# Attention of a macaron layer: stationary half-column values, two-half scores, probabilities scaled on GpSimd, and a unit matrix turned first

## The diff under test

The scores of a head are three float16 products (high by high, high by low, low by high) over the 64 partitions on which the head lies, one head of the pair on the lower partitions and one on the upper, each into a bank of its own; the DMA copies between partition halves are gone, and the high and low parts of a projection are written by one instruction of 128 partitions, where there were two of 64. ScalarE's exponential gives the sums along with the probabilities, VectorE takes the reciprocals, and GpSimd multiplies the probabilities of a pair by them in place. The values are stationary (64 columns), the turned probabilities of 4 heads (512 columns) move, and the two key/value heads of a unit of 4 pairs go to the lower and the upper half of the output's partitions. The result has the heads already turned, so no turning of heads is left. The output product of a unit follows two units behind. Probabilities have 4 buffers and scores 3, where each had 2; three of four copies of turned probabilities are ScalarE's. The low part of wo is made during the projections. At the kernel's start TensorE turns the unit matrix 40 times and no longer waits there for the other constants.

The long runs of removed lines are left out here; they stand in the kernel above.

```diff
@@ -228,23 +233,22 @@
         qT = take(QC, 2, TB * P // 2).bitcast(F16)
-        kT = take(KVH, 2, TB * P // 2).bitcast(F16)
-        q_low = take(4, TB * P // 2).bitcast(F16)
...
...
+        kT = take(KC, 2, TB * P // 2).bitcast(F16)
+        prob = take(4, 2, 2 * P)
+        assert used[0] == 26624
+        vx = take(TB, KVH, HD)
+        prob_t0 = used[0]
+        probT = take(2, 2, 2, REP, P)
+        wo32 = arena[:, prob_t0:prob_t0 + QC * DIM].rearrange("p (c n) -> p c n", n=DIM)
+        scores = take(3, 2, 2 * P)
+        headsT = take(2, 2, REP * P // 2).bitcast(F16).rearrange("p b a (r n) -> p b a r n", n=P)
+        prob_sum = take(4, 2)
+        prob_rec = take(4, 2)
+        low = take(3, 2)
         a_mv = take(NT, 2)
         a_rstd = take(NT)
...
@@ -424,19 +420,6 @@
             sp.dma_start(kn[:, :], kn_in).then_inc(s_load, 16)
             sp.wait_ge(s_const, N_CONST)
             moe_sync(sp, moe[0])
...
             sp.wait_ge(a["res"], NT)
             moe_sync(sp, moe[1])
...
+        def attention_gpsimd(g):
+            for n in range(BATCHES * PAIRS):
+                c0 = 0 if n % PAIRS // QC else P
+                g.wait_ge(a["rec"], n + 1)
+                g.tensor_tensor(prob[:, n % 4, :, c0:2 * P], prob[:, n % 4, :, c0:2 * P],
+                                prob_rec[:, n % 4, :].unsqueeze(2).broadcast_to([P, 2, 2 * P - c0]),
+                                ALU.mult).then_inc(a["even"], 1)
         @block.gpsimd
...
         def _(g):
@@ -564,7 +555,7 @@
             fix(g.affine_select(out=dist[:, :], in_=dist[:, :], compare_op=ALU.is_ge, fill=MASKED,
                                 base=WINDOW - P, pattern=[[1, 2 * P]], channel_multiplier=-1))
             moe_gpsimd(g, moe[0])
-
+            attention_gpsimd(g)
             moe_gpsimd(g, moe[1])
...
@@ -735,8 +727,14 @@
                     turn_hidden(last - 1, GROUP - 1)
                 routed_down(last - d, GROUP - d, GROUP - d)
+        def evicted(b, n):
+            if n % REP == 0:
+                return "pt_dve", (PAIRS * b + n) // REP + 1
+            return "pt_act", (REP - 1) * (PAIRS * b // REP) + n - n // REP
         def attention_tensor(pe):
-            X, U, PJ, SC, PT, O = bank[6:8], bank[4:6], bank[0:4], bank[0:2], bank[2:4], bank[4:6]
+            X, U, PJ, PT, O, Y = bank[6:8], bank[4:6], bank[0:4], bank[4:6], bank[6], bank[7]
+            SC = (bank[0:2], bank[2:4])
             pe.wait_ge(s_rows_w, 32)
...
...
+                    for qp, kp in ((0, 0), (0, 1), (1, 0)):
+                        for hh in range(2):
+                            mine = slice(HD * hh, HD * (hh + 1))
+                            mm = pe.matmul(SC[n % 2][hh][:, c0:2 * P],
+                                           qT[mine, c, qp, t * P:(t + 1) * P],
+                                           kT[mine, c // REP, kp, (t - 1) * P + c0:(t + 1) * P],
+                                           start=(qp == kp == 0), stop=(qp == 1))
                     mm.then_inc(a["s"], 1)
                 def turn_probs(n):
-                    t = n // 16
-                    pe.wait_ge(a["p"], N + n + 1)
+                    t = n // QC
+                    pe.wait_ge(a["even"], N + n + 1)
                     if n >= 2:
-                        pe.wait_ge(a["pt_act" if n % 2 == 0 else "pt_dve"], (N + n) // 2)
+                        name, count = evicted(b, n - 2)
+                        pe.wait_ge(a[name], count)
                     for hh in range(2):
                         for kt in range(0 if t else 1, 2):
                             mm = pe.transpose(PT[n % 2][:, (2 * hh + kt) * P:(2 * hh + kt + 1) * P],
-                                              prob[:, n % 2, hh, kt * P:(kt + 1) * P], ident[:, :])
+                                              prob[:, n % 4, hh, kt * P:(kt + 1) * P], ident[:, :])
                     mm.then_inc(a["pt"], 1)
...
+                def values(u, kt):
...
+                    t, j = u // KC, u % KC
+                    first = 0 if t else 1
+                    if kt == first:
+                        for n in (REP * u, REP * u + REP - 1):
+                            name, count = evicted(b, n)
+                            pe.wait_ge(a[name], count)
+                        if u == 0:
+                            pe.wait_ge(a["pj_act"], 2 * (b + 1))
+                            pe.wait_ge(a["pj_dve"], 2 * (b + 1))
+                        else:
+                            pe.wait_ge(a["h_lo"], U0 + u)
                     for hh in range(2):
...
+                        mm = pe.matmul(O[HD * hh:HD * (hh + 1), :], vx[:, t - 1 + kt, 2 * j + hh, :],
+                                       probT[:, u % 2, kt, hh].rearrange("p r q -> p (r q)"),
+                                       start=(kt == first), stop=(kt == 1))
+                    if kt == 1:
+                        mm.then_inc(a["pv"], 1)
+                def out_step(u, r):
+                    t, j = u // KC, u % KC
+                    if r == 0:
+                        if b == 0 and t == 0:
+                            pe.wait_ge(a["wolo"], j + 1)
+                        if j == 0 and t > 0:
                             pe.wait_ge(a["res"], TB * b + t)
...
+                        pe.wait_ge(a["h_lo"], U0 + u + 1)
+                    for hp, wp in ((0, 0), (0, 1), (1, 0)):
+                        mm = pe.matmul(Y[:, 0:DIM], headsT[:, u % 2, hp, r, :],
+                                       wo[:, wp, REP * j + r, :],
+                                       start=(j == 0 and r == 0 and hp == wp == 0),
+                                       stop=(j == KC - 1 and r == REP - 1 and hp == 1))
+                    if r == REP - 1:
                         mm.then_inc(a["y"], 1)
...
+                for n in range(4):
+                    score(n)
+                for n in range(PAIRS):
+                    u, r = n // REP, n % REP
+                    turn_probs(n)
+                    if n + 4 < PAIRS:
+                        score(n + 4)
+                    if u >= 2:
+                        out_step(u - 2, r)
+                    if u >= 1 and r == 1 and u > KC:
+                        values(u - 1, 0)
+                    if u >= 1 and r == 2:
+                        values(u - 1, 1)
+                for r in range(REP):
+                    out_step(UNITS - 2, r)
+                for kt in range(2):
+                    values(UNITS - 1, kt)
+                for r in range(REP):
+                    out_step(UNITS - 1, r)
                 pe.wait_ge(a["res"], TB * (b + 1))
...
@@ -1084,50 +1071,52 @@
                 act.wait_ge(moe[0].x, NT)
                 for i in range(KC + QC):
                     act.wait_ge(a["pj"], 24 * b + i + 3)
...
+                    if i < KC:
+                        dst, w = kT[:, i, 0], kn[:, i:i + 1]
+                    else:
+                        dst, w = qT[:, i - KC, 0], qn[:, i - KC:i - KC + 1]
+                    nc.scalar.activation(dst, PJ[(i + 2) % 4][:, :], ACT.Copy, scale=w
+                                         ).then_inc(a["hi"], 1)
                 values_out(2)
-                N = PAIRS * b
+                N, U0 = PAIRS * b, UNITS * b
                 def exps(n):
-                    c0 = 0 if n // 16 else P
-                    if n >= 2:
-                        act.wait_ge(a["pt"], N + n - 1)
+                    c0 = 0 if n // QC else P
+                    if N + n >= 4:
+                        act.wait_ge(a["pt"], N + n - 3)
                     for hh in range(2):
                         act.wait_ge(a["low"], 2 * (N + n) + hh + 1)
...
+                        nc.scalar.activation(prob[:, n % 4, hh, c0:2 * P],
+                                             scores[:, n % 3, hh, c0:2 * P], ACT.Exp,
+                                             bias=low[:, n % 3, hh:hh + 1], scale=-1.0,
+                                             accum_out=prob_sum[:, n % 4, hh:hh + 1]
+                                             ).then_inc(a["p"], 1)
+                def heads_high(u):
+                    act.wait_ge(a["pv"], U0 + u + 1)
+                    if U0 + u >= 2:
+                        act.wait_ge(a["y"], U0 + u - 1)
+                    nc.scalar.copy(headsT[:, u % 2, 0].rearrange("p r n -> p (r n)"), O[:, :]
+                                   ).then_inc(a["h_hi"], 1)
+                for n in range(3):
+                    exps(n)
                 for n in range(PAIRS):
-                    if n % 2 == 0:
+                    u, r = n // REP, n % REP
+                    if u >= 1 and r == REP - 1:
+                        heads_high(u - 1)
+                    if r != 0:
                         act.wait_ge(a["pt"], N + n + 1)
...
+                        if U0 + u >= 2:
+                            act.wait_ge(a["pv"], U0 + u - 1)
+                        elif r == 1 and u == 0:
+                            act.wait_ge(a["wolo"], 4)
```

(109 more changed lines are left out.)

131 lines of the change are left out of this document (7 added, 124 removed).

## What the kernel has to compute

```python
def attention(x, wq, wk, wv, wo, q_norm_w, k_norm_w):    # x: (2, 512, 256)
    xq = rms_norm(x @ wq.T, q_norm_w)    # 32 heads of 64
    xk = rms_norm(x @ wk.T, k_norm_w)    # 8 heads of 64, each serves 4 query heads
    xv = x @ wv.T
    ...
    allowed = (dist <= 0) & (dist >= -128)       # dist = key position - query position
    bias = where(allowed, slope[head] * dist, -inf)
    attn = softmax(xq . xk / sqrt(64) + bias)
    return (attn . xv) @ wo.T
x = x + 0.5 * ffn(layernorm(x))
x = x + attention(layernorm(x))
x = x + 0.5 * ffn(layernorm(x))
```

## Baseline

| what | value |
|---|---|
| median of 3 runs | 924.62 us (917.14 to 926.57) |
| the profiled execution: its time, its span | 920.14 us, 918.0 us |
| PE, DVE, ACT, POOL busy | 88%, 75%, 55%, 35% of the span |
| mean granted TensorE clock | 0.967 |
| chain that ended last | PE 60%, DVE 12%, DMA 8%, ACT 7%, issue 7%, POOL 4% |

### Profiler output for the unedited kernel

The page is one execution under the profiler, slowest core; times in us unless marked ns, Lnnn a source line. Parts: engine busy times, 40 slices in busy tenths (PEclk is TensorE's granted clock), DMA queues, the critical chain, the costliest instruction groups (busy, mean ns, idle before and its releaser), DMA issues.

```text
span 918.0 us, 16591 instructions
## 1 busy us (share of the span) xinstructions
PE 812.2 (88%) x5202; PEld 578.1 (63%) x5202; DVE 687.7 (75%) x1896; ACT 509.4 (55%) x1161; POOL 321.1 (35%) x346
## 2 busy tenths in 40 slices
PE   5979999998886889999989999999997999999950
PEld 4755556555463348999964389999865555666520
DVE  4978897776668889677647986766587889877638
ACT  3555666664463676565525875655455656656510
POOL 3547777777510000000000000000044777777730
PEclk9999999999998899999989999999999999999985
DMA  7707999886574330000001400000250689998648
GB/s 249 294 29 256 308 308 311 296 306 216 177 233 174 66 73 2 2 2 1 2 1 36 94 10 1 1 2 2 89 200 17 222 292 306 310 301 300 226 134 272
DMA packets 53635, 140.47 MB, mean 153 GB/s; under 512 B 8816, under 2 KB 30448, under 8 KB 53168
## 3 DMA queue, kind: packets, MB, share of 16 engines
q1 hardware_dynamic: 40880, 104.82, 35.6%
q0 software_dynamic: 12672, 34.62, 11.0%
HBM read 112.40 MB, written 20.71 MB: 145 GB/s over the span
## 4 chain that ended last, share of the span: by engine, by line
PE 60%; DVE 12%; DMA 8%; ACT 7%; issue 7%; POOL 4%; SPq 0%; ACTq 0%; DVEq 0%; POOLq 0%
PE bank L703 10%; PE bank L855 9%; PE bank L682 6%; PE bank L842 5%; PE bank L829 5%; PE bank L882 5%; DMA arena<-in_wr 5%; PE bank L680 4%; ACT arena L1093 4%; PE bank L613 4%; PE bank L605 3%; PE bank L692 2%; DVE arena L1511 2%; DVE x_res L1413 2%; DVE x_res L1390 2%
## 5 line engine op out<-in xcount | busy, mean ns | idle before, releaser
L478 POOL TENSOR_TENSOR hid<-arena 128x176 f32<-128x176 f32 x32 | 23.6, 742 | 464.5 <-ACT arena L944 464.5
L1104 ACT ACTIVATE arena<-arena 128x256 f32<-128x256 f32 (+1 forms) x256 | 109.1, 474 | 89.4 <-DVE arena L1525 86.3
L462 POOL DMA_INDIRECT parts<-arena x132 | 136.3, 1033 | 60.7 <-issue 29.8
L456 POOL DMA_INDIRECT arena<-table_x,arena x132 | 137.0, 1038 | 39.7 <-issue 34.5
L703 PE MATMUL bank<-arena 128*128 128x352 f16 x792 | 139.6, 312 | 10.8 <-DVE arena L1268 8.9
L1268 DVE SCALAR_TENSOR_TENSOR arena<-arena 128x704 f16<-128x704 f32 x132 | 119.7, 908 | 13.8 <-ACT arena L948 13.6
L1525 DVE CUSTOM_DVE_ANT_0 arena<-arena,bank 128x256 f32<-128x256 f32 (+1 forms) x256 | 88.3, 383 | 55.1 <-PE bank L829 54.3
L948 ACT ACTIVATE arena<-arena 128x704 f16<-128x704 f32 x132 | 104.5, 793 | 22.9 <-DMA arena<-in_wr 22.6
L855 PE MATMUL bank<-arena 128*128 128x65 f32 x896 | 116.7, 271 | 0.2
L855 PEld LDWEIGHTS bank<-arena 128*128 128x128 f32 x896 | 111.0, 193 | 1.6 <-DVE arena L1548 0.5
L999 ACT ACTIVATE arena<-bank 128x176 f32<-128x176 f32 x132 | 41.9, 317 | 124.3 <-PE bank L703 124.2
(11 more groups left out here) (196 smaller groups left out, 1424.7 us busy)
## 6 DMA issues: line engine op xcount, KB each, us to landing
arena<-in_wm SPq DMA_DIRECT2D x60, 960.0 KB, 5.2
arena<-parts SPq DMA_DIRECT2D x16, 768.0 KB, 10.2
arena<-in_wr SPq DMA_DIRECT2D x60, 96.0 KB, 6.8
arena<-in_wm SPq DMA_DIRECT2D x12, 480.0 KB, 3.5
arena<-arena SPq DMA_DIRECT2D x64, 64.0 KB, 2.0
arena<-table_x,arena POOLq DMA_INDIRECT x132, 5.5
parts<-arena POOLq DMA_INDIRECT x132, 5.5
rows_or_wo<-in_wqn SPq DMA_DIRECT2D x1, 2048.0 KB, 17.3
```

Of the source, the lines that this page charges most:

```text
L456: g.indirect_dma_start(out=blk[:, slot], out_offset=None, in_=table_x[c], in_offset=bass.IndirectOffsetOnAxis(ap=index.bitcast(U32), axis= ...
L462: g.indirect_dma_start(out=parts[c], out_offset=bass.IndirectOffsetOnAxis(ap=index.bitcast(U32), axis=0), in_=y_sb[:, r], in_offset=None). ...
L1104: e = nc.scalar.activation(prob[:, n % 2, hh, c0:2 * P], scores[:, n % 2, hh, c0:2 * P], ACT.Exp, bias=low[:, n % 2, hh:hh + 1], scale=-1.0)
```

## Expected

TensorE was taken to bound the attention loop before, other engines after. Savings of 29 (steady pairs), 5 (short pairs, low-part work), 8 (projections), 8 (behind the loops) and 2 (start), about 52 us, gave 873 us, range 847 to 903.

## Measured

The kernel now needs 2.7% less time.

The kernel after takes 896.78 us (median of 4 runs, 891.38 to 902.01) where the one before took 924.46 us; the ratio of the runs is 0.9733, with a 95% interval of 0.9691 to 0.9774 (the two medians alone give 0.970). That is 2.7% faster. The prediction was 873 us with a range of 847 to 903: the sign was right and the time lay inside the range, but the saving was about half of the 52 us forecast. The profiled execution took 902.01 us, the longest of the four, with a span of 899.8 us.

The account below looks back on a forecast made before the run.

Parts of the forecast that it names:

- then other engines bound the loop: Attention loop, steady pairs: with TensorE needing 1.5 us, GpSimd and ScalarE set 1.85 us a pair, saving 29 us over 96.
- the vanished low-part work: First attention loop: this work gone, together with the 32 short pairs, was to save 5 us.
- halves run side by side: Attention loop: two heads' score matmuls overlap, 0.33 us not 0.66; value matmuls overlap, 0.43 us a pair not 0.86.
- GpSimd was put too high: Attention loop: GpSimd's multiplication of 512 elements was estimated at 1.4 to 2.1 us, from 1055 ns for 256.
- Projections and ends: Projections at full pace, 0.21 us a matmul, save 8 us; turns and most output products behind the loops going save 8.
- The turned unit matrix at the start: Kernel start: turning the unit matrix warms the clock and hides in the initial wait, saving 2 us.
- the sum: Whole kernel: all forecast savings added, about 52 us.

## Review

### Why the prediction was wrong in its size

**Main cause.** The kernel was to save 52 us and saved 27.7 at the medians (18.2 between the two profiled spans). The attention's loops were to save 34 us and saved 9.8 between first and last turning of the probabilities. The step that failed first is that TensorE would need 1.5 us for a steady pair of heads and "then other engines bound the loop", at 1.85 us. TensorE stayed the bound, at 1.94 us a pair, 2.00 with the longer unit of each query tile (before: about 2.13), and the 96 steady pairs saved 16.8 us and not 29. Its work is cut into pieces that use the whole array, half its rows or half its columns in turn, and each change between them costs 0.10 us. A unit of four pairs has 12 changes, 1.2 of its 7.77 us; 6.1 us are work at the durations of the trace before, 0.24 us is a wait, and 0.2 us are 0.05 more inside each of the two value steps and 0.06 more at each turning behind one. Shown by an added matmul of 16 columns in every pair: on half the rows instead of all of them, the same turning took 0.85 us and not 0.65 in the trace (the two kernels took 934.21 and 911.57 us, one run each, but about half of that difference lies in the short pairs, at a lower clock). And by an exchange of two steps of TensorE that takes away 2 of the 12 changes: the unit fell to 7.56 us. The Trainium skill's page "TensorEngine Tiling (Array Packing)", section "Key Properties", states that a change of tiling mode drains TensorE; the traces show a cost at each change, 0.10 us, and not the drain itself.

**The other half of the loops' miss: the short pairs.** The 16 pairs of each batch's first query tile see one key tile. With the vanished low-part work they were to save 5 us, and they lost 6.9: 19.6 and 16.4 us before, 21.5 and 21.4 after. That is a miss of 12 us, as large as that of the steady pairs. In both batches TensorE works there for 10.2 us at a granted clock of 0.50, its 1.2 GHz level (335.5 to 345.7 and 509.5 to 519.8 us); before, it did for 3.4 us in the first batch and not at all in the second. Rows of the windows, kernel after (us; PE, PEld, DVE, ACT, POOL busy; granted clock):

```profile
339.00:344.00 5.00, 5.00 (x29) 1.86 (x28) 2.32 (x17) 3.75 (x17) 2.63 (x5) 0.50 0.00 0
512.00:516.00 4.00, 4.00 (x34) 2.00 (x34) 2.59 (x20) 3.95 (x20) 2.42 (x5) 0.50 0.00 0
520.00:525.00 5.00, 4.95 (x48) 2.71 (x48) 3.07 (x22) 4.09 (x19) 2.45 (x4) 1.00 0.02 5
```

and kernel before:

```profile
537.00:541.00 4.00, 3.89 (x43) 3.63 (x41) 3.54 (x23) 3.03 (x11) 0.00 (x0) 1.00 0.00 0
```

If all of TensorE's work there ran twice as long as at full clock, the low stretches cost at most 5.1 us a batch (an estimate, half of 10.2), against 1.7 us in all before. What the changes between array shapes add in the short pairs was not measured. Why the clock fell is open. Ahead of the second batch's stretch TensorE stood for 2.17 us, waiting for the first probabilities to come through exponential, reciprocal and GpSimd, ahead of the first batch's for 0.83; but from 509.5 to 519.8 it was busy for 10.28 of 10.3 us, and no run took the first wait away.

**A wait not foreseen: the output bank.** In one unit of four the first output product of a query tile waits for VectorE to read the product of the tile before out of the one bank that both use. TensorE stands for 1.16 us and the unit takes 8.76 us and not 7.77; with three such waits a batch that is 6 us over both loops. Before, TensorE stood idle for 0.1 us in the steady pairs of a batch, after for 5.6. No run took this wait away.

**What was right: halves run side by side.** Six score matmuls of 64 partitions took 0.43 us with a change included, and the two heads' value matmuls ran side by side (1.01 us for four records of 512 columns). Taken at 0.33 and 0.86, they were the right mechanism without the changes around them.

**GpSimd was put too high, without harm.** The estimate was 1.4 to 2.1 us for 512 elements; the trace after has 1.04 us. The nearest row before, 1.06 us for 256, was no guide to it. With the multiplication left out the kernel took 898.41 us, no less than with it, so GpSimd does not hold up the loop. The Trainium skill's "GPSIMD Engine Reference", section "3.1 Elementwise — side-by-side cycle accounting", gives 4497 ns for 2048 elements of a float32 addition, 2.2 ns each with all overhead; the multiplication here measured 2.0 ns each.

**Projections and ends: right, somewhat small.** One instruction of 128 partitions where there were two of 64 was to give 8 us and gave 5.4; the turned heads and the output product behind the loops were to give 8 and gave 6.5.

**Given back behind the attention, and not foreseen: 5.2 us.** Before, VectorE normalised seven of the eight tiles for the second FFN while TensorE was busy for 5.4 us with the last output product. After, that product is only 1.5 us long, and the normalisation (VectorE, kernel after) stands in the open:

```profile
628.91 1.49 PE L870 MATMUL bank<-rows_or_wo,arena 128*128 128x256 f16 x12 [1.42 <-DVE arena L1522]
...
630.05 2.35 DVE L1138 TENSOR_SCALAR arena<-x_res,arena 128x256 f32<-128x256 f32 x7
632.32 0.41 DVE L1144 SCALAR_TENSOR_TENSOR x_res<-bank,x_res 128x256 f32<-128x256 f32 x1
...
632.79 1.12 PE L570 MATMUL bank<-ident,arena 128*128 128x128 f32 x4 [2.39 <-DVE x_res L1144]
```

TensorE waits 2.39 us where it waited 0.52, and then ran the router stage, its part in choosing the experts, at 0.50 of its clock, 9.95 us instead of 6.05. With 38 turns of the unit matrix put around the last output product that stage took 6.0 us again and the first routed matmul came 56.9 us behind the last output product (58.5 without them, 53.3 before), but the kernel's median stayed at 896.79 us. In the kernel without GpSimd's multiplication the clock stayed at 1.00 behind the same wait, and it was 54.5 us. So the low clock explains the slow stage and up to 4 of the 5.2 us; what of the rest is order of transfers and what is chance between runs stays open.

**The turned unit matrix at the start.** It ended the first router stage sooner (first shared matmul at 15.05 instead of 18.81 us), but only 1.6 to 3 us of that was left at the start of the attention in the profiled runs; the sum had 2. In the other kernels with the same first FFN the attention's first work began up to 3.3 us earlier or 2.8 later than in the kernel after, so the term is not settled.

### What to carry to other kernels

Half-array matmuls that run side by side save what their columns say only where they stand in long runs: count the changes between whole array, row halves and column halves in an inner loop, and price each (0.10 us here) like an instruction. Read a price like this one from the start times of the steady loop: the whole kernels differed by 22.6 us, of which 12 lay in the short pairs, where the clock was low for longer. Before grouping work to save changes, look at which buffer the next group waits for; with two banks for the turned probabilities, grouping lost more than the changes cost. With one bank for the output product, each new query tile waited for VectorE (1.16 us here). When a tail is shortened, list what other engines did under it, since that comes out into the open.

### What the runs showed of the hardware

- A change between whole-array matmuls and matmuls on half the rows costs TensorE 0.10 us (0.85 against 0.65 us for the same turning, two changes). The change from row half to column half is no cheaper: six score matmuls take 0.43 us ahead of values as ahead of whole-array work.
- GpSimd's multiplication in place, with an operand repeated along the free dimension, took 1.04 us for 512 float32 elements a partition with VectorE reading mostly PSUM beside it; its addition of two SBUF operands had taken 1.06 us for 256 in the FFN.
- ScalarE's exponential of 256 elements with sums is issued about every 0.50 us, and the read of the sum, 0.19 us in the trace, lies mostly under the next one.
- TensorE ran for 10.2 us at a granted clock of 0.50 at the start of each batch's loop (509.5 to 519.8 us in the second), though it was busy for 10.28 of those 10.3 us. Behind the last output product two kernels show the same wait of 2.4 us, with the router stage at 0.50 in one (9.95 us) and at 1.00 in the other (7.1 us).
